# A softmax round of a graph network: exclusive running maximum, one subtraction, exponents bent on ScalarE, two operands in PSUM

## What was changed

The running maximum becomes exclusive: `bound` at an edge is the maximum of the segment's edges before it, with the penalty of the edge's own start already added. The scan is now max with the logit, then add the next edge's penalty, so `keep` is loaded one byte further on (`keep_next`). One subtraction, `diff` = bound minus logit, replaces the three operations. ScalarE splits it: relu(diff) and relu(-diff) are the two negated exponents, and two exponentials of 512 columns replace the one of 1024. The logit is written to a PSUM bank (`psL`, which is psV[1]) and the rescale factor to another (`psF`, which is psS[1]). Those banks held the second buffer of the transposed sums, so these now have one buffer (psS[0] and psV[0]). Three waits change with the single buffers: the next logit waits for the subtraction one unit back, the rescale factor's exponential waits for the numerator scan one unit back, and PE's transposes wait for ScalarE's copy one unit back. Since the stored maxima now leave the last edge out, the two seam messages are loaded apart (`seam_src`, `seam_msg`) and joined by one more VectorE step at the end.

```diff
+        seam_src = sb("seam_src", [1, 2], I32)
+        seam_msg = sb("seam_msg", [1, 2, D])
...
-        def run_max(r, a, b):
+        def bound(r, a, b):
             return big[:, r * HB + a:r * HB + b]
-        def logit(r):
+        def diff(r):
             return big[:, r * HB + 520:r * HB + 520 + UE]
...
+        psF, psL = psS[1], psV[1]
...
+        keep_next = keep_d[:, 1:1 + HALF].rearrange("h (l e) -> h l e", e=PAD)
...
-            def load_keep(n, q):
+            def load_keep(n, q, rows=keep_l):
                 for h in range(2):
                     sp.dma_start(keep[D * h:D * h + D, q, :],
-                                 keep_l[h, n].partition_broadcast(D)).then_inc(keep_loaded[q], 16)
+                                 rows[h, n].partition_broadcast(D)).then_inc(keep_loaded[q], 16)
...
+            sp.wait_ge(s_ready, done(LAYERS * UNITS - 1))
+            sp.wait_ge(keep_loaded[0], LAYERS * TURNS * 32 + 32)
+            load_keep(0, 0, keep_next)
...
+            column = sp.value_load(seam_i[0:1, 1:2], min_val=0, max_val=HALF - 1)
+            sp.dma_start(seam_src[0:1, 0:1], src_seam[0:1].rearrange("(a b) -> a b", a=1)).then_inc(seam_src_in, 16)
+            sp.dma_start(seam_src[0:1, 1:2], src_seam[1:1 + HALF].rearrange("(a b) -> a b", a=1)[:, bass.ds(column, 1)])\
+                .then_inc(seam_src_in, 16)
+            sp.wait_ge(seam_src_in, 32)
+            sp.wait_ge(table_stored, 16 * NG * (LAYERS + 1))
+            for h in range(2):
+                node = sp.value_load(seam_src[0:1, h:h + 1], min_val=0, max_val=NP - 1)
+                sp.dma_start(seam_msg[:, h, :], table[bass.ds(node, 1), :]).then_inc(seam_parts_in, 16)
...
-                    load_keep(i * LAPS + (q + 1), 1 - q)
+                    load_keep(i * LAPS + (q + 1), 1 - q, keep_next)
...
-                act.wait_ge(diff_ready, freed(v, 2))
-                nc.scalar.activation(logit(r), message_bank(j)[:, :], ACT.Copy, scale=t_col[:, 0:1]).then_inc(logit_ready, 1)
+                act.wait_ge(diff_ready, freed(v, 1))
+                nc.scalar.activation(psL[:, :], message_bank(j)[:, :], ACT.Copy, scale=t_col[:, 0:1]).then_inc(logit_ready, 1)
                 if x == 0:
-                    act.wait_ge(keep_loaded[q], (i + LAYERS * TURNS) * 32 + 32)
+                    act.wait_ge(keep_loaded[q], i * 32 + (LAYERS * TURNS * 32 + (64 if q == 0 else 32)))
+                act.wait_ge(max_ready, freed(v, 2))
                 nc.scalar.activation(pre[:, r, :], keep[:, q, x * UE:(x + 1) * UE], ACT.Copy,
                                      scale=FAR, bias=-FAR).then_inc(pen_ready, 1)
 
             def middle(i, j):
                 v, r = i * TURN + j, j % 2
+                w = v + LAYERS * UNITS
+                fall, rise = expo(r)[:, 0:UE], expo(r)[:, UE:2 * UE]
+                act.wait_ge(max_ready, done(v))
+                act.dma_start(max_u[v], bound(r, 0, UE)).then_inc(max_stored[r], 16)
+                act.wait_ge(s_ready, freed(w, 2))
                 act.wait_ge(diff_ready, done(v))
-                nc.scalar.activation(expo(r), expo(r), ACT.Exp).then_inc(exp_ready, 1)
-                act.wait_ge(max_ready, done(v))
-                act.dma_start(max_u[v], run_max(r, 1, UE + 1)).then_inc(max_stored[r], 16)
+                nc.scalar.activation(rise, diff(r), ACT.Relu)
+                nc.scalar.activation(fall, diff(r), ACT.Relu, scale=-1.0).then_inc(bend_ready, 1)
+                act.wait_ge(bend_ready, done(v))
+                nc.scalar.activation(rise, rise, ACT.Exp, scale=-1.0)
+                act.wait_ge(s_ready, freed(w, 1))
+                nc.scalar.activation(psF[:, :], fall, ACT.Exp, scale=-1.0).then_inc(exp_ready, 1)
...
-                for q, bank in ((0, psS[r]), (1, psV[r])):
+                for q, bank in ((0, psS[0]), (1, psV[0])):
                     ins = nc.scalar.activation(rows[:, q], bank[:, :].rearrange("p (k h f) -> p k h f", k=K, h=2), ACT.Copy)
...
-                pe.wait_ge(so_ready, freed(w, 2))
-                for tile, bank in ((sT, psS[r]), (afill, psV[r])):
+                pe.wait_ge(so_ready, freed(w, 1))
...
-                nc.vector.tensor_copy(run_max(r, 0, 1), run_max(1 - r, UE, UE + 1)).then_inc(carry_ready, 1)
+                nc.vector.tensor_copy(bound(r, 0, 1), bound(1 - r, UE, UE + 1)).then_inc(carry_ready, 1)
                 dve.wait_ge(carry_ready, done(v))
                 dve.wait_ge(logit_ready, done(v))
                 dve.wait_ge(pen_ready, done(v))
-                nc.vector.tensor_tensor_scan(run_max(r, 1, UE + 1), pre[:, r, :], logit(r), run_max(r, 0, 1),
-                                             ALU.add, ALU.max).then_inc(max_ready, 1)
+                nc.vector.tensor_tensor_scan(bound(r, 1, UE + 1), psL[:, :], pre[:, r, :], bound(r, 0, 1),
+                                             ALU.max, ALU.add).then_inc(max_ready, 1)
                 dve.wait_ge(max_ready, done(v))
-                tt(expo(r)[:, 0:UE], run_max(r, 0, UE), run_max(r, 1, UE + 1), ALU.subtract).then_inc(fall_ready, 1)
-                tt(expo(r)[:, UE:2 * UE], logit(r), run_max(r, 1, UE + 1), ALU.subtract)
-                dve.wait_ge(fall_ready, done(v))
-                tt(expo(r)[:, 0:UE], expo(r)[:, 0:UE], pre[:, r, :], ALU.add).then_inc(diff_ready, 1)
+                dve.wait_ge(bend_ready, freed(v, 2))
+                tt(diff(r), bound(r, 0, UE), psL[:, :], ALU.subtract).then_inc(diff_ready, 1)
 
             def back(i, j):
 
                 v, r = i * TURN + j, j % 2
                 w = v + LAYERS * UNITS
+                rise = expo(r)[:, UE:2 * UE]
                 dve.wait_ge(exp_ready, done(v))
-                tt(weighted(r), expo(r)[:, UE:2 * UE], message_bank(j)[:, :], ALU.mult).then_inc(weighted_ready, 1)
+                tt(weighted(r), rise, message_bank(j)[:, :], ALU.mult).then_inc(weighted_ready, 1)
                 dve.wait_ge(s_turned, freed(w, 2))
-                nc.vector.tensor_tensor_scan(afill[:, r, :], expo(r)[:, 0:UE], expo(r)[:, UE:2 * UE],
+                nc.vector.tensor_tensor_scan(afill[:, r, :], psF[:, :], rise,
                                              afill[:, 1 - r, UE - 1:UE], ALU.mult, ALU.add).then_inc(den_ready, 1)
                 dve.wait_ge(weighted_ready, done(v))
-                nc.vector.tensor_tensor_scan(sT[:, r, :], expo(r)[:, 0:UE], weighted(r),
+                nc.vector.tensor_tensor_scan(sT[:, r, :], psF[:, :], weighted(r),
                                              sT[:, 1 - r, UE - 1:UE], ALU.mult, ALU.add).then_inc(s_ready, 1)
...
-            dve.wait_ge(seam_parts_in, 64)
+            dve.wait_ge(seam_parts_in, 96)
...
+            step(nc.vector.scalar_tensor_tensor(out=seam_max, in0=seam_msg[:, :, :], scalar=t_col[0:1, 0:1], in1=seam_max,
+                                                op0=ALU.mult, op1=ALU.max))
```

More of the change, by code:

```diff
@@ L110, in late_steps, with build @@
     return range(sum(LATE[:x]), sum(LATE[:x + 1]))
-def build(nc, x, src, src_rows, dst, dst_before, dst_last, attr, msg_w, msg_b, upd_w, upd_b, w1, b1, w2, b2, t, out):
+def build(nc, x, src, src_rows, src_seam, dst, dst_before, dst_last, attr, msg_w, msg_b, upd_w, upd_b, w1, b1, w2, b2, t, out):
     with ExitStack() as ctx:
@@ L299, in build @@
         max_ready = sem("max_ready")
-        fall_ready = sem("fall_ready")
+        bend_ready = sem("bend_ready")
         diff_ready = sem("diff_ready")
@@ L305, in build @@
         max_stored = [sem(f"max_stored{j}") for j in range(2)]
+        seam_src_in = sem("seam_src_in")
         seam_parts_in = sem("seam_parts_in")
@@ L575, in _ @@
             zeros = So[:, :, :].rearrange("p r f -> p (r f)")[:, 0:ZW].unsqueeze(1)
-            for s in (m_ready, so_ready, logit_ready, pen_ready, exp_ready):
+            for s in (m_ready, so_ready, logit_ready, pen_ready, bend_ready, exp_ready):
                 act.sem_inc(s, CREDIT)
@@ L868, in back @@
                 pe.wait_ge(s_ready, done(w))
-                pe.wait_ge(so_ready, freed(w, 2))
-                for tile, bank in ((sT, psS[r]), (afill, psV[r])):
+                pe.wait_ge(so_ready, freed(w, 1))
+                for tile, bank in ((sT, psS[0]), (afill, psV[0])):
                     for k in range(K):
@@ L930, in _ @@
             nc.vector.memset(So[:, :, :], 0.0).then_inc(zero_ready, 1)
-            for s in (filled, pre_ready, s_ready, carry_ready, max_ready, fall_ready, diff_ready, weighted_ready, den_ready):
+            for s in (filled, pre_ready, s_ready, carry_ready, max_ready, diff_ready, weighted_ready, den_ready):
                 dve.sem_inc(s, CREDIT)
@@ L1157, in _ @@
             dve.wait_ge(table_stored, 16 * NG * (LAYERS + 1))
-            step(nc.vector.memset(run_max(1, UE, UE + 1), -FAR))
+            step(nc.vector.memset(bound(1, UE, UE + 1), -FAR))
             step(nc.vector.memset(sT[:, 1, UE - 1:UE], 0.0))
@@ L1260 @@
```

(3 more changed lines are left out.)

## The program it belongs to

```python
msg = jax.nn.relu(x[src]) + EPS
logits = msg * t
seg_max = jax.ops.segment_max(logits, dst, num_segments=N)
e = jnp.exp(logits - seg_max[dst])
denom = jax.ops.segment_sum(e, dst, num_segments=N)
w = e / denom[dst]
agg = jax.ops.segment_sum(msg * w, dst, num_segments=N)
out = agg + x
h = jax.nn.relu(out @ W1 + b1)
return h @ W2 + b2
```

## Where the time went without the edit

| | |
|---|---|
| runs | 8067.42, 8080.09, 8074.37 us; median 8074.37 |
| profiled execution | 8068.78 us; its span in the profile 8067.0 us |
| busy share of the span | PE 81%, DVE 69%, POOL 74%, ACT 18% |
| softmax round | the last quarter of the span |

### One profiled run, no edit

The page is one execution under the profiler, slowest core; times in us unless marked ns, Lnnn a source line. Parts: engine busy times, 40 slices in busy tenths (PEclk is TensorE's granted clock), DMA queues, the critical chain, the costliest instruction groups (busy, mean ns, idle before and its releaser), DMA issues. The chain is left out here.

```text
span 8067.0 us, 145303 instructions
## 1 busy us (share of the span) xinstructions
PE 6564.0 (81%) x45919; PEld 3711.8 (46%) x45919; DVE 5527.5 (69%) x9564; ACT 1418.0 (18%) x2340; POOL 5953.1 (74%) x5779
## 2 busy tenths in 40 slices
PE   2699999999499999999859999999957667776676
PEld 1355555555255555555435555555534444444444
DVE  6466666666366666666546666666669899999987
ACT  0011111111111111111101111111113333333332
POOL 3777777776677777777577777777757777777775
PEclk9999998999699989999779899998968888888886
DMA  8344444444244444444234444444424343333342
GB/s 330 84 109 106 109 106 109 109 107 105 51 106 106 107 111 108 108 107 107 71 82 106 111 107 107 107 107 111 107 52 117 112 120 117 117 115 118 116 119 79
DMA packets 1179963, 883.92 MB, mean 110 GB/s; under 512 B 802587, under 2 KB 954846, under 8 KB 1179294
## 3 DMA queue, kind: packets, MB, share of 16 engines
q1 hardware_dynamic: 731246, 318.10, 15.7%
q0 software_dynamic: 185456, 195.90, 13.2%
q10 hardware_dynamic: 262720, 361.38, 12.6%
HBM read 500.40 MB, written 374.35 MB: 108 GB/s over the span
## 5 line engine op out<-in xcount | busy, mean ns | idle before, releaser
L514 POOL DMA_INDIRECT G<-table,idx x5376 | 5535.1, 1030 | 1661.9 <-issue 1648.8
L777 PE MATMUL psN<-oh,pieces 128*64 128x512 bf16 x32928 | 3883.7, 394 | 0.9 <-issue 0.6
L777 PEld LDWEIGHTS psN<-oh,pieces 128*64 128x64 bf16 x32928 | 1867.3, 114 | 1780.0 <-issue 248.7
L1039 DVE TENSOR_SCALAR oh<-away 128x1024 bf16<-128x1024 int16 x5488 | 2115.4, 443 | 192.7 <-PE psN L777 115.2
L1075 DVE TENSOR_TENSOR_SCAN afill<-keep,afill,psV 128x512 f32<-128x512 uint8 x588 | 752.4, 1280 | 963.9 <-PE psV L794 955.3
L609 ACT ACTIVATE psN<-pre 128x512 f32<-128x512 f32 x588 | 354.0, 602 | 2524.8 <-DVE pre L1079 2502.7
L1079 DVE TENSOR_TENSOR pre<-afill,psB 128x512 f32<-128x512 f32 x504 | 346.6, 688 | 654.6 <-PE psB L803 653.6
L803 PEld LDWEIGHTS psB<-ident,G 128*128 128x128 f32 x4032 | 559.1, 215 | 471.1 <-issue 429.5
L613 ACT ACTIVATE So<-psS 128x512 f32<-128x512 f32 x588 | 351.0, 597 | 2361.8 <-PE psS L818 2361.8
L1086 DVE TENSOR_TENSOR_SCAN sT<-keep,sT,psN 128x512 f32<-128x512 uint8 x588 | 746.5, 1270 | 0.0
L794 PE MATMUL psV<-ident,V 128*128 128x128 f32 x2352 | 393.6, 295 | 376.5 <-DMA V<-start_rows 256.9
(11 more groups left out here) (142 smaller groups left out, 3651.7 us busy)
## 6 DMA issues: line engine op xcount, KB each, us to landing
V<-start_rows SPq DMA_DIRECT2D x1176, 128.0 KB
sums<-So ACTq DMA_DIRECT2D x1176, 128.0 KB
numden<-So ACTq DMA_DIRECT2D x392, 256.0 KB
G<-table,idx POOLq DMA_INDIRECT x5376
near<-src_rows SPq DMA_DIRECT2D x112, 512.0 KB
start_rows<-So ACTq DMA_DIRECT2D x32, 1617.0 KB, 12.0
keep<-keep_d SPq DMA_DIRECT2D x224, 224.0 KB
maxima<-big ACTq DMA_DIRECT2D x196, 256.0 KB, 2.7
```

What stands on the lines that cost most here:

```text
L514: pool.indirect_dma_start(out=G[:, g, k, h, :], out_offset=None, in_=table, in_offset=bass.IndirectOffsetOnAxis(ap=idx[:, q, c + 2 * k + h ...
L777: ins = pe.matmul(psD[D * h:D * h + D, :], pieces[:, a, s, :], oh[:, n, h * UE:(h + 1) * UE], start=(a == 0 and s == 0), stop=False, skip_ ...
L1039: ts(oh[:, oh_at(q, a), :], away[:, q, :], float(a), None, ALU.is_equal).then_inc(oh_ready, 1)
```

## Measured

The edit saved 2.5% of the run time.

The changed kernel takes 7869.59 us (median of 4 runs, 7867.73 to 7875.22) against 8075.53 before (median of 4, 8067.42 to 8080.09): a ratio of 0.9747, 95% interval 0.973 to 0.9764. Forecast were 7865 us and faster. The span of the profiled execution fell from 8067.0 to 7865.9 us.

The account below looks back on a forecast made before the run. POOL's gathers were taken to bound the softmax round, before and after. Own time 8068.8 - 218 (faster gathers) + 8 (trailing consumers) = 7859 us, so 7865 for a median; range 7830 to 7965, chance 0.84.

Parts of the forecast that it names:

- The bound before: Softmax round before the change: POOL's gathers set the pace at 69.9 us a lap, the consumers need 65.6.
- The gathers: POOL's gathers in the softmax round fall from 1.457 to 1.294 us from start to start, -218 us over the round.
- The consumers' lap: Softmax round: PE, VectorE and ScalarE need 61.5 us a lap after the change, against POOL's 62.1.
- 27.5, 23.0 and 11.0: Consumers' us per lap: three ten- or nine-comparison units, the stretch round the dense unit, and the lap's first unit.
- the first rival: Softmax round: consumers become the bound at 63 to 66 us a lap; 7923 us, between 7890 and 7965; chance 0.22.
- the likeliest case: Softmax round: POOL stays the bound at about 62 us a lap; 7865 us, range 7830 to 7890; chance 0.62.
- The sign that I had named for this: In the softmax round, POOL waiting for PE's transposes by whole us would show that the consumers bind.
- The charge of +8 us: Softmax round: 0.3 us a lap, half the margin, over 28 laps, for consumers that fall behind with little to catch up.
- The new waits: Softmax round: waits of next logit, rescale exponential and PE's transposes under single buffers all hide beside VectorE's own order.
- The third rival: Softmax round: ScalarE's queue, a 7.0 us cycle, becomes the bound at 70.7 us a lap; about 8090 us; chance 0.06.
- Seam and keep: Extra SP loads cost nothing, or a few us once without cover; the extra VectorE step at the end nothing to 0.7.

## Afterwards

### Why the prediction came out as it did

**The bound before: right.** POOL's gathers set the round. The written-out loop on the kernel before, which shortens only the consumers, gave nothing.

**The gathers: right, and near in size.** Forecast was 1.294 us from start to start; with the gathers as the bound again they measured 1.294 and 1.287. What holds a gather up is what the rows suggested. With the same VectorE operations, 0.94 becomes 1.7 to 1.9 us in the rows shown when the second stream moves from PSUM to SBUF. The Trainium skill ("SBUF — State Buffer", "Who interferes with whom") says that a VectorE instruction with two SBUF inputs contends with a GpSimd instruction that reads SBUF, and infers that descriptor generation needs the write side. The inference, which the prediction took to speak against the rows, does not hold for these gathers: by it the kernels with operands in SBUF would have stayed at 7870, and they took 7927 to 7980. The rule ahead of it may agree, since the gathers read their indices from the SBUF tile `idx`; no run here takes that apart. My reading "a VectorE operation with two SBUF inputs holds the gather up" needs one limit: the gather has to start while the operation runs. One that is already under way when L1178 starts keeps its 0.94, which fits a mean of 987 ns with two such operations in every unit.

**The consumers' lap: the step that failed.** "Sum 61.5 us, against POOL's 62.1 ... POOL stays the bound by 0.6 us a lap." The parts were 27.5, 23.0 and 11.0. Measured in the turn above: 27.0 for three ten- and nine-hot units (6784.41 to 6811.40), 22.7, and 11.5 in one lap but 14.3 in the other. The missed term is the first unit of a turn, where PE's loop steps back. I took the first unit from one lap only, the second of a turn, and counted it for both. The trace of before had the missed term just ahead of the lap that I read:

```profile
7002.04 1.08 PE L855 MATMUL psN<-ident,G 128*128 128x128 f32 x4 [2.06 <-issue]
```

The lap is 62.8 on the mean, above the gathers' 61.9 (48 x 1.29), so the consumers set the round, as in the first rival, at a price near the likeliest case: 0.9 us a lap. The sign that I had named for this, POOL waiting for PE's transposes by whole us, did not come; POOL waited for its next indices instead.

**The charge of +8 us** stood for consumers that trail POOL. In the outcome they do, though for that other reason: the stretch of the gathers came out at 1748.9 against the forecast 1738 + 8, and the tail grew by 8.9 us, because the consumers were further behind at the last gather. The forecast own time was 7859, the profiled one 7867.7. That they lie so close is in part luck: the charge was half of a margin that the round did not have. With POOL as the bound, which is what was forecast, the kernel with the written-out loop takes 7839 us.

**The new waits: hidden in the ten-hot units, as forecast, with one mark on the trace.** VectorE waited 89.2 us for ScalarE's penalty in front of the maximum scan; the written-out kernel has 89.6 there and is bound by the gathers, so it cost nothing in that one. Whether it costs anything in the changed kernel, where the consumers bind, is not shown. The third rival (ScalarE's queue sets the round, slower) is refuted by ten-hot units of 9.2 us; the terms of its cycle add up to 7.1 and not 7.0, and nothing hangs on that. Seam and keep: their parts were not measured apart; up to the first gather the span is 2.7 us shorter, not longer.

### What to carry to other kernels

When a gather engine sets the pace, look at the operands of VectorE's operations beside it before counting VectorE's time: here operations with two SBUF inputs cost their time through the gathers. Moving one stream to PSUM and saving operations each gave less than half of what both gave together, since with one of them alone the other side still held the round back. After such a relief, add up the next bound over a whole loop body, its first and last unit included, because the step back of a loop can be the term that decides. An edit that gives nothing under one bound (writing out PE's loop: 0.9993) can give 28 to 53 us under the next.

### What the runs showed of the hardware

- A gather that started in a scan with two SBUF streams took up to 1.91 us in the rows shown instead of 0.94, and ended 0.74 to 0.76 us after that scan. One that was under way when an operation with two SBUF inputs started kept its 0.94. The cost does not follow the summed length of such operations (1.392 us for each gather where scaling gave 1.42).
- PE's loop step cost 2.40 us in the turn shown, without any wait that the profile shows, and the whole unit 2.7 us. The core's instruction packets fell from 502 to 465 when the loop was written out:

```profile
q8 instruction: 502, 8.22, 0.4%
```
```profile
q8 instruction: 465, 7.62, 0.4%
```

The Trainium skill ("Runtime: NRT & Kernel Launch", "Instruction fetch mechanics") says that a branch taken to code outside the fetched window must load it before execution goes on. The fewer packets agree with that, but no run here shows the load itself.
